# Audio layer on one core: table loads of ScalarE in two blocks, scores a slot ahead, router inside the last branch, branches of the first iteration interleaved

**Profiler page.** One profiled execution on the slowest core, in us unless ns is written; L12 is line 12 of the kernel. 1 busy time (PEld: TensorE's weight loads), 2 busy tenths in 40 slices (PEclk: granted clock), 3 DMA queues, 4 the chain that ended last, 5 costly groups with the idle time before them and its releaser, 6 DMA issues.

```text
span 959.0 us, 14857 instructions
## 1 busy us (share of the span) xinstructions
PE 802.6 (84%) x4784; PEld 665.7 (69%) x4784; DVE 693.3 (72%) x1708; ACT 554.3 (58%) x1392; POOL 302.6 (32%) x393
## 2 busy tenths in 40 slices
PE   4578888888888898888888888888888988988875
PEld 2457677776777687777777777767776776776764
DVE  3846778768678678687787686687787787786743
ACT  7355475465565655654754655656656556556555
POOL 1523234225133233333343242242332332333111
PEclk7569999999999999999999999999999999999896
DMA  8000000000000000000000000000000000000000
GB/s 323 0 6 6 6 1 12 1 12 12 1 12 12 1 12 12 1 12 11 2 12 10 3 12 1 12 12 1 12 12 1 11 8 0 7 7 0 6 7 12
DMA packets 7709, 14.40 MB, mean 15 GB/s; under 512 B 792, under 2 KB 6864, under 8 KB 7248
## 3 DMA queue, kind: packets, MB, share of 16 engines
q1 hardware_dynamic: 7632, 13.45, 3.9%
HBM read 10.30 MB, written 3.15 MB: 14 GB/s over the span
## 4 chain that ended last, share of the span: by engine, by line
DVE 46%; PE 27%; issue 15%; ACT 7%; POOL 5%; DMA 0%; POOLq 0%; DVEq 0%; ACTq 0%
PE ctl L434 7%; DVE hm_hi L928 6%; DVE work L967 6%; DVE work L1003 3%; PE ctl L443 3%; DVE gl L942 3%; PE pa L412 3%; DVE work L965 2%; DVE xf L1061 2%; ACT mexp L743 2%; POOL rs L376 2%; DVE work L1030 2%; DVE holo L1025 2%; PE pb L412 2%; ACT gh L720 2%
## 5 line engine op out<-in xcount | busy, mean ns | idle before, releaser
L335 POOL TENSOR_TENSOR hm_lo<-gl,mexp 128x256 fp32r<-128x256 f32 x144 | 121.5, 863 | 388.2 <-DVE gl L942 388.2
L434 PE MATMUL ctl<-w2e_hi,hm_hi 128*128 128x512 f32 (+1 forms) x432 | 170.1, 401 | 3.1 <-DVE hm_hi L928 1.7
L434 PE MATMUL ctl<-w2e_lo,hm_hi 128*128 128x512 f32 (+1 forms) x432 | 159.2, 380 | 0.0
L928 DVE TENSOR_TENSOR hm_hi<-ge,mexp 128x256 fp32r<-128x256 f32 x144 | 89.6, 632 | 48.6 <-ACT mexp L743 38.6
L443 PE MATMUL ctl<-w2e_hi,hm_lo 128*128 128x512 f32 (+1 forms) x432 | 112.7, 380 | 3.0
L434 PEld LDWEIGHTS ctl<-w2e_hi,hm_hi 128*128 128x128 f32 x432 | 87.8, 203 | 26.2 <-DVE hm_hi L928 14.9
L443 PEld LDWEIGHTS ctl<-w2e_hi,hm_lo 128*128 128x128 f32 x432 | 77.9, 202 | 33.7 <-POOL hm_lo L335 20.4
L713 ACT ACTIVATE ge<-pa,par 128x128 f32<-128x128 f32 x192 | 53.7, 355 | 81.8 <-PE pa L412 81.8
L434 PEld LDWEIGHTS ctl<-w2e_lo,hm_hi 128*128 128x128 f32 x432 | 88.6, 205 | 11.4
L731 ACT ACTIVATE work<-ctl 128x256 f32<-128x256 f32 (+1 forms) x144 | 68.9, 479 | 38.8 <-PE ctl L446 38.8
L412 PE MATMUL pa<-x1T,par 128*128 128x128 f32 x768 | 89.7, 275 | 0.0
(11 more groups left out here) (175 smaller groups left out, 1838.2 us busy)
## 6 DMA issues: line engine op xcount, KB each, us to landing
out_dram<-y SPq DMA_DIRECT2D x24, 128.0 KB, 1.7
work<-params_dram SPq DMA_DIRECT2D x1, 2560.0 KB, 10.4
xa<-x_dram SPq DMA_DIRECT2D x16, 128.0 KB, 2.3
work<-params_dram SPq DMA_DIRECT2D x1, 1664.0 KB, 13.9
par<-params_dram SPq DMA_DIRECT2D x1, 1280.0 KB, 16.5
xa<-x_dram SPq DMA_DIRECT2D x8, 119.0 KB
par<-params_dram SPq DMA_DIRECT2D x1, 530.5 KB, 4.6
work<-params_dram SPq DMA_DIRECT2D x1, 512.0 KB, 3.6
```

What stands on the lines that cost most here:

```text
L335: TT(hm[1][:, j, c, :], gl[:, c, :], pairs(tile, j, c), ALU.mult).then_inc(done, 1)
L434: mm(dst[:, a:z], hm[0][:, j, c, :], w2e[i][:, c, a:z], start=(c == 0 and i == 0), stop=False)
L928: V.tensor_tensor(hm[0][:, j, c, :], ge[:, c, :], pairs(tile, j, c), ALU.mult).then_inc(done, 1)
```

**Old kernel.**

- median of 3 runs (lowest, highest): 964.01 us (958.92, 969.05)
- profiled execution: its time, its span: 960.8 us, 959.0 us
- granted TensorE clock, mean: 0.932
- busy: PE, DVE, ACT, POOL: 802.6 us (84%), 693.3 us (72%), 554.3 us (58%), 302.6 us (32%)
- chain that ended last, by engine: DVE 46%, PE 27%, issue 15%, ACT 7%, POOL 5%
- gl of two neighbouring slots starts at: 475.63 us, 511.57 us
- between them: xf ends, lg starts, mask transposes start: 499.06 us, 505.58 us, 507.72 us
- TensorE waits for x1 (L975): 42.3 us, 22 times
- ScalarE in the slot: each of three table loads: 1.28 us

**Task.**

```python
# per segment of 256 rows, every second row: 8 x 3 tiles of 128 rows x 256
attn = softmax(x @ x.T / sqrt(256)) @ x
h = attn + (n + gate * corr(decay_scan(conv(n, bind_key)), unbind_key))      # n = layernorm(attn)
xf = layernorm(h)
logits = gelu(xf @ router_w1 + router_b1) @ router_w2 + router_b2
topk_p, topk_i = top_k(softmax(logits), 2); topk_p /= sum(topk_p)
v, integrated = 0, xf
for _ in range(2):
    ctx = concatenate([integrated, v])
    # the shared unit and the two chosen experts, each:
    a, b, g = split(gelu(ctx @ w1 + b1) @ w2 + b2, 3)
    v_next = sigmoid(a) * v - softplus(b) * (integrated - mu)
    x_next = integrated + 0.1 * sigmoid(g) * v_next
    # weighted: sw * shared + (1 - sw) * (topk_p[0] * first + topk_p[1] * second)
    halt = sigmoid(gelu(integrated @ halt_w1 + halt_b1) @ halt_w2 + halt_b2)
    integrated += halt * (x_next - integrated); v += halt * (v_next - v)
out = h + xf + integration_weight * (gelu(integrated @ refine_w1 + refine_b1) @ refine_w2 + refine_b2)
```

**Modification.**

- The scores of a tile are made one slot earlier (z is t+3 in place of t+2), with six x buffers in place of three, and the loop has one more slot at its start. The exponential keeps its tile (e is t+2) but is done half a slot later than the scores, between ScalarE's second and third unit of t.
- ScalarE's table loads: exp and gelu around the exponential, softplus and gelu around the two softpluses, which move ahead of the second iteration's expert units. That is four loads a slot in place of three.
- Second iteration, last branch on TensorE: its first 512 columns of high parts come ahead of the transposes of xf; the router's hidden layer, the first chunk of the shared and expert hidden layers and the logits come between its high and low parts; the transposes of x2 come behind it. The refinement's first hidden chunks come behind the mask transposes.
- First iteration: the high parts of both expert branches come first, then ends and low parts; VectorE makes both hm_hi ahead of gl. The refinement's products with the high part come ahead of the transposes of x1.

The diff (declarations and unchanged lines are cut):

```diff
@@ -32,6 +32,7 @@
 BR = 3
+NX = 2 * NS
 LN_EPS = 1e-5
@@ -74,6 +75,7 @@
         self.low = self.n if low is None else low
+        self.x, self.turn = self.n % NX, self.n // NX
 
@@ -169,7 +171,7 @@
 
-        xa = [sb(f"xa{s}", [P, D]) for s in range(NS)]
+        xa = [sb(f"xa{s}", [P, D]) for s in range(NX)]
         xT = sb("xT", [P, KD, P])
@@ -278,7 +280,7 @@
 
-            for t in range(-2, NT + 3):
+            for t in range(-3, NT + 3):
                 slot(Tile(t // NS, t % NS))
@@ -301,12 +303,12 @@
             def slot(t):
-                z, o = t.at(3), t.at(-3)
+                z, o = t.at(4), t.at(-3)
                 if z.exists() and z.low > 1:
                     rows = TAIL if z.s == NS - 1 else P
-                    passed(sp, att_ps, z, back=NS)
+                    passed(sp, att_ps, z, back=NX)
                     src = x_pairs[bass.ds(z.b * (SEQ // DIL) + z.s * P, rows), 0:D]
-                    sp.dma_start(xa[z.s][0:rows, :], src).then_inc(x_in[z.s], 16)
+                    sp.dma_start(xa[z.x][0:rows, :], src).then_inc(x_in[z.x], 16)
                 if o.exists():
@@ -422,32 +424,47 @@
 
-            def expert_control(dst, j, tile, hi_v, end_v, lo_g, end_sb, done, ncols):
-
-                spans = [(a, min(ncols, a + 512)) for a in range(0, ncols, 512)]
+            def spans(ncols):
+
+                return [(a, min(ncols, a + 512)) for a in range(0, ncols, 512)]
+
+            def expert_hi(dst, j, tile, hi_v, a, z):
+
+                for c in range(PC):
+                    if j == 0 and a == 0 and c == 2:
+                        passed(pe, hi_v, tile, per=3, step=2)
+                    for i in range(2):
+                        mm(dst[:, a:z], hm[0][:, j, c, :], w2e[i][:, c, a:z], start=(c == 0 and i == 0), stop=False)
+
+            def expert_end(dst, j, tile, end_v, ncols):
+
+                passed(pe, end_v, tile, per=2, step=j + 1)
+                for a, z in spans(ncols):
+                    mm(dst[:, a:z], hm[0][:, j, PC, :], w2a[:, 1 + j, a:z], start=False, stop=False)
+
+            def expert_lo(dst, j, tile, lo_g, end_sb, done, ncols):
+
                 rows = MR if j == 0 else P
-                for a, z in spans:
-                    for c in range(PC):
-                        if j == 0 and a == 0 and c == 2:
-                            passed(pe, hi_v, tile, per=3, step=2)
-                        for i in range(2):
-                            mm(dst[:, a:z], hm[0][:, j, c, :], w2e[i][:, c, a:z], start=(c == 0 and i == 0), stop=False)
-                passed(pe, end_v, tile, per=2, step=j + 1)
-                for a, z in spans:
-                    mm(dst[:, a:z], hm[0][:, j, PC, :], w2a[:, 1 + j, a:z], start=False, stop=False)
                 passed(pe, lo_g, tile, per=3, step=2 * j + 1)
-                for a, z in spans:
+                for a, z in spans(ncols):
                     for c in range(PC):
                         if j == 0 and a == 0 and c == 2:
                             passed(pe, lo_g, tile, per=3, step=2)
                         mm(dst[:, a:z], hm[1][:, j, c, :], w2e[0][:, c, a:z], start=False, stop=False)
                 passed(pe, end_sb, tile, per=2, step=j + 1)
-                for a, z in spans:
+                for a, z in spans(ncols):
                     last = mm(dst[:, a:z], end[tile.s][0:rows, j, :], w2b[0:rows, 1 + j, a:z], start=False, stop=True)
                 last.then_inc(done, 1)
 
+            def expert_control(dst, j, tile, hi_v, end_v, lo_g, end_sb, done, ncols):
+
+                for a, z in spans(ncols):
+                    expert_hi(dst, j, tile, hi_v, a, z)
+                expert_end(dst, j, tile, end_v, ncols)
+                expert_lo(dst, j, tile, lo_g, end_sb, done, ncols)
+
             def slot(t):
-                z, f, n, m, o = t.at(2), t.at(1), t.at(-1), t.at(-2), t.at(-3)
+                z, f, n, m, o = t.at(3), t.at(1), t.at(-1), t.at(-2), t.at(-3)
                 if t.exists():
@@ -489,20 +506,31 @@
                         passed(pe, u1_sb, t, back=1, per=BR, step=2)
-                    expert_control(ctl[1], 0, t, hm1_v, en1_v, hl1_g, eb1_sb, u1_ps, 2 * D)
+                    expert_hi(ctl[1], 0, t, hm1_v, 0, 2 * D)
 
                 if f.exists():
                     passed(pe, eT_sb, f)
                     if t.exists():
                         passed(pe, me_sb, t, per=2)
                     else:
-                        passed(pe, smax_v, f)
-                    mm(pd[:, 0:D], eT[:, :], xa[f.s][:, :], start=True, stop=True).then_inc(att_ps, 1)
+                        passed(pe, smax_v, f.at(1))
+                    mm(pd[:, 0:D], eT[:, :], xa[f.x][:, :], start=True, stop=True).then_inc(att_ps, 1)
 
                 if t.exists():
                     passed(pe, hm1_v, t, per=3)
                     passed(pe, u1_sb, t, per=BR, step=1)
-                    expert_control(ctl[0], 1, t, hm1_v, en1_v, hl1_g, eb1_sb, u1_ps, 2 * D)
+                    expert_hi(ctl[0], 1, t, hm1_v, 0, 2 * D)
+                    expert_end(ctl[1], 0, t, en1_v, 2 * D)
+                    expert_lo(ctl[1], 0, t, hl1_g, eb1_sb, u1_ps, 2 * D)
+                    expert_end(ctl[0], 1, t, en1_v, 2 * D)
+                    expert_lo(ctl[0], 1, t, hl1_g, eb1_sb, u1_ps, 2 * D)
+
+                if o.exists():
+                    passed(pe, rgh_sb, o)
+                    passed(pe, y_v, o, back=1)
+                    for w in range(2):
+                        for c in range(REF // P):
+                            mm(refined, rgp[0][:, c, :], r2[w][:, c, :], start=(w == 0 and c == 0), stop=False)
 
@@ -519,21 +547,18 @@
                     passed(pe, rgl_g, o)
-                    passed(pe, y_v, o, back=1)
-                    for i, (part, w) in enumerate(((0, 0), (0, 1), (1, 0))):
-                        for c in range(REF // P):
-                            last = mm(refined, rgp[part][:, c, :], r2[w][:, c, :], start=(i == 0 and c == 0),
-                                      stop=(i == 2 and c == REF // P - 1))
+                    for c in range(REF // P):
+                        last = mm(refined, rgp[1][:, c, :], r2[0][:, c, :], start=False, stop=(c == REF // P - 1))
                     last.then_inc(rl2_ps, 1)
 
                 if z.exists():
-                    pe.wait_ge(x_in[z.s], 16 * (z.b + 1))
+                    pe.wait_ge(x_in[z.x], 16 * (z.turn + 1))
                     if n.exists():
                         passed(pe, x1T_sb, n)
                     elif f.exists():
                         passed(pe, eT_sb, f)
                     for q in range(KD):
-                        last = nc.tensor.transpose(pc[:, q * P:(q + 1) * P], xa[z.s][:, q * P:(q + 1) * P], ident)
+                        last = nc.tensor.transpose(pc[:, q * P:(q + 1) * P], xa[z.x][:, q * P:(q + 1) * P], ident)
                     last.then_inc(xT_ps, 1)
@@ -548,6 +573,8 @@
                         passed(pe, mv1_v, f)
+                    else:
+                        passed(pe, smax_v, z, back=1)
                     for q in range(KD):
@@ -601,6 +628,11 @@
 
+                if n.exists():
+                    passed(pe, hm2_v, n, per=3)
+                    passed(pe, u2_sb, n, per=BR, step=1)
+                    expert_hi(ctl[1], 1, n, hm2_v, 0, 512)
+
                 if f.exists():
@@ -608,14 +640,33 @@
                 if n.exists():
-                    passed(pe, hm2_v, n, per=3)
-                    passed(pe, u2_sb, n, per=BR, step=1)
-                    expert_control(ctl[1], 1, n, hm2_v, en2_v, hl2_g, eb2_sb, u2_ps, 3 * D)
+                    expert_hi(ctl[1], 1, n, hm2_v, 512, 3 * D)
+                    expert_end(ctl[1], 1, n, en2_v, 3 * D)
 
                 if f.exists():
                     passed(pe, xfT_sb, f)
                     passed(pe, mv2_v, f)
                     hidden(pd, HID, w1r, range(1), xfT, KD, rh_ps)
+
+                    if f.low == 0:
+                        pe.wait_ge(par_in[1], 16)
+                    if n.exists():
+                        passed(pe, th2_sb, n)
+                    else:
+                        passed(pe, th1_sb, f, back=1)
+                    hidden(pb, P, w1s, range(1), xfT, KD, s1_ps)
+
+                    if n.exists():
+                        passed(pe, e2_sb, n, per=2)
+                    else:
+                        passed(pe, e1_sb, f, back=1, per=2)
+                    hidden(pa, P, w1e, range(1), xfT, KD)
+
+                    passed(pe, rh_sb, f)
+                    mm(pd[:, 0:E], rh[:, :], pv("w2r", HID), start=True, stop=True).then_inc(lg_ps, 1)
+
+                if n.exists():
+                    expert_lo(ctl[1], 1, n, hl2_g, eb2_sb, u2_ps, 3 * D)
 
@@ -628,35 +679,9 @@
                     last.then_inc(x2T_ps, 1)
-                if f.exists():
-
-                    if f.low == 0:
-                        pe.wait_ge(par_in[1], 16)
-                    if n.exists():
```

(123 more changed lines are left out.)

**Outcome.** The edit saved 5.2% of the run time.

The kernel takes 913.93 us after the change (median of 4 runs, 912.3 to 914.24) against 963.42 us before; the ratio is 0.948, 95% interval 0.943 to 0.953. The forecast was 921 us, and the range of 902 to 948 us holds the time.

The account below looks back on a forecast made before the run. One chain through VectorE, TensorE and ScalarE was taken to close each 35.9 us slot, table loads beside it. 964 us less 48 (2.0 in each of about 24 slots) plus 5 at the ends gives 921 us, range 902 to 948.

Parts of the forecast that it names:

- The path from xf to the logits: Second iteration's last branch on TensorE: work moved into the idle time for xf or behind the logits saves about 3.0 us.
- What is given back behind the logits: TensorE behind the logits: 1.4 + 0.4 + 1.4 us of work against VectorE's 2.1 makes mask transposes about 1.1 us later.
- ScalarE's blocks: ScalarE: exp block (about 3.1 us) fits ahead of x1T; softplus block (about 4.2 us) takes 3.45 us idle before second ge.
- the way to the other side: ScalarE's blocks overrun by 0.8 and 1.3 us, xfT is copied late: slots 0.6 us longer, 979 us; slower by over 1%: 0.05.
- A slot at full clock: Loop slots, 35.9 us apart before: net 2.0 us shorter in each of about 24, 48 us in all.
- run without a pause from gl to xf: VectorE's part of the chain that closes each slot: claimed to have no waits, 23.5 us.
- The two ends: Start and end of the run: one more opening slot and table loads in empty slots add about 5 us.
- the slot before: Loop of the kernel before the change: slots taken to follow one another 35.9 us apart.

**Why the prediction was right.**

The main cause of the measured gain of 49.5 us (963.42 to 913.93 us, ratio 0.948) is that the router now runs ahead of the last branch's low part, and that ScalarE, with its table loads in two blocks, is free to copy xfT when the router needs it. With these two alone, the branches of the first iteration one behind the other as before, the kernel took 918.46 us. Neither does it alone: with TensorE's new order alone it took 994.61 us, with the scores a slot ahead and the table loads in two blocks alone 983.22 us.

- **The path from xf to the logits.** The forecast took about 3.0 us from it: half of the last branch's high parts ahead of xf, its low parts and the transposes of x2 behind the logits. It measured 7.46 us before and 4.51 us after, 2.95 us less. VectorE's wait for the logits went from 94.0 to 8.5 us, since its work on x2 now ends just as they come (in one slot the logits are done at 489.76 us, and lg, VectorE's first step on them, starts at 489.79 us).
- **What is given back behind the logits.** The forecast said 1.1 us, because the low part, x2 and the rest of pa are longer than VectorE's choice of the experts. With the router order and the table blocks, without the interleaving, the mask transposes start 3.13 us behind lg instead of 2.14, 1.0 us later, and lg to the end of x1 grew from 14.01 to 14.80 us, 0.8 us. The sign and the cause were right: on TensorE the low part went in 1.61 us, x2's transposes in 0.22 us and the rest of pa in 1.34 us, 3.17 us against the forecast's 3.2. The last 0.2 us come back between the masks and gl. The interleaving of the first iteration's expert branches takes another 0.3 us off, to 14.48 us.
- **ScalarE's blocks.** The forecast said that the exponential's block fits ahead of x1T and that the softplus block ends about when VectorE comes to ge. Without the interleaving it does not quite: x1 to the second gl takes 10.16 us instead of 9.55, with it 9.78 us, so 0.2 us a slot are lost in the end. The loads, beside the chain before, are now on it: ScalarE has 30% of the chain that ended last, and 7% before. The forecast's reason for the blocks was too thin, though: it called the loads neutral in the sum and named a late copy of xfT only as the way to the other side; in fact that copy decides. With TensorE's new order and the three loads still in one block, ScalarE ended the copy 3.4 us behind the transposes, TensorE idled 2.38 us for it, and its clock fell behind that wait in 19 of the last 20 slots.
- **A slot at full clock.** Forecast 2.0 us shorter in 24 slots, 48 us (its own terms, 3.0 less 1.1 us, give 1.9 us and 46 us); measured 35.9 to 33.7 us, 2.2 us, or 44 us in the last 20. The slots ahead of these did not get shorter. The forecast also had VectorE run without a pause from gl to xf; it waits there 0.9 and 0.5 us for GpSimd in both kernels, which changes nothing in the sum.
- **The two ends.** The term was mis-sized: forecast 5 us, measured 10.8 us: +8.0 us up to the first logits, +5.5 us in the three slots behind them, and -2.7 us behind the last. Of the first 8.0 us, 6.4 are five more table loads of 1.28 us on the opening's chain (eight there instead of three), since ScalarE loads its sets in the empty slots too. The 5.5 us come with the interleaving: without it these three slots take 92.2 us, against 94.5 us before and 100.0 us after.
- **What the sum left out.** It took 35.9 us for the slot before. That holds for 6 of the last 20 slots; 14 were about 37.5 us long, because TensorE's granted clock fell to half, 13 times behind a wait of 2.0 us for xf and once behind one of 1.95 us for x1. After the change 9 of 20 slots have a fall, and most cost 1.0 us instead of 1.5. With matmuls of no use in TensorE's long waits, both kernels run their last 20 slots without a fall, in 939.7 us before and 901.1 us after: 38.6 us of the gain, the longer opening taken off, are order, and about 11 us clock. In the last 20 slots alone it is 44 and 13 us. That 921 us came within 7 us of 913.93 is in part luck: against 13 us of gain that the sum did not have stand 4 us fewer from the order and 6 us more at the ends (by the two profiled executions, which lie 46.5 us apart, the medians 49.5).

The way to the other side was that both blocks overrun their gaps, the copy of xfT comes late, and a slot gets 0.6 us longer, 979 us. In the kernel after it did not come about: the copy starts 0.5 us behind the start of the transposes (486.75 us against 486.27 us). One piece of it is real, though: with the scores and the table blocks alone the second gl came 0.6 us later in each slot, and the kernel took 983.22 us.

The Trainium skill, page "ScalarE: Activation LUTs", section "Table sets: the hidden batching unit", advises to batch the calls by set. The runs do not agree where the batch stands in somebody's way: here four loads a slot in place of three are faster by 45 us once TensorE's order needs ScalarE early, and slower by 20 us where it does not. The same page, section "What ACT_TABLE_LOAD costs", gives about 1,283 ns for a load; the trace agrees with 1.28 us.

**What to carry to other kernels.**

A block of slow work on an engine beside the critical path costs nothing only as long as nobody needs that engine in the middle of it: before moving a short step to the front of the path, look up in the timeline what the engine that copies or converts its data does at that moment, and split that block first. Two edits of this kind can each make the kernel slower and together make it faster, so a bad result of one alone does not speak against the pair. And before multiplying a saving by the number of slots, list the lengths of all slots: where they come in two sizes, look at the granted clock.

**What the runs showed of the hardware.**

- TensorE's granted clock fell to half behind waits of only 1.6 to 2.4 us, in kernels that keep it busy over 80% of the time: in 14 of the last 20 slots of the kernel before, 9 of the kernel after, and all 20 with the new order of the last branch alone. The same wait did not bring a fall in every slot, and filling the wait for xf alone (953.58 us) left 12 falls, all behind the wait for x1, where the kernel before has one.
- The length of the wait alone does not tell how often the clock falls. With the wait for x1 at 1.56 us (the kernel after) 9 of 20 slots have a fall, with the first iteration's branches not interleaved and the wait at 1.94 us only 3. What decides it was not found.
- In these kernels filling the waits with matmuls whose results are thrown away made them faster: 963.42 to 939.7 us, and 913.93 to 901.1 us. It was not tried beyond this program.
- A fall cost 1.5 us a slot behind the wait for xf, where the path to the logits is TensorE's work, and as much behind that for x1 where the first iteration's branches come one behind the other (35.9 us instead of 34.4), but 1.0 us behind that for x1 in the kernel after. Why it is less there was not tested.
